# A hand-planned attention and FP4 layer on one core: local attention groups taken as soon as their keys are there, first loads and chains reordered

## The chip, the cores and the metric

One core of a Trainium2 chip. The time is the device time of one execution in microseconds (us); the median of the runs is compared. The engines are TensorE (PE; its weight loads are listed apart as PEld), VectorE (DVE), ScalarE (ACT), GpSimd (POOL) and SyncE (SP, which issues loads and stores).

## The reference, cut to what matters

The input is 2048 tokens of 128 floats. Two attentions run one after the other, and an FP4 feed-forward (FFN) runs beside them on the same normalized input:

```python
xn = layernorm(x)
# global: q = rms(xn) @ g_wq; latent = rms(xn) @ g_kv_down; k = latent @ g_k_up; v = latent @ g_v_up
#         rope, norm per head, causal softmax, @ g_wo
x1 = xn + global_latent_attn(rmsnorm(xn))
# local: 16 heads of 8, 4 key heads, a window of 32 tokens, @ l_wo
a = x1 + local_gqa_attn(rmsnorm(x1))
f = fp4_linear(silu(fp4_linear(xn, w_gate)) * fp4_linear(xn, w_up), w_down)   # blocks of 16, E2M1
out = x + a + f
```

Local attention of a token needs the global attention's result for it and for the 31 tokens before it. The FFN needs only `xn`.

## The kernel before, in words

The tokens are cut into four chunks of 512 (`SIZES`). For each kind of attention and each chunk, two **groups** (`gp`, two key heads each) of **quads** are computed. A quad is four score tiles ("blocks") of up to 512 columns: PE multiplies keys by queries (L1225, L1239; local L1213, L1230), ACT takes the exponential of two blocks at a time (L1175, 128x1024), PE multiplies the result by the values into the one accumulator `o_acc` (L1265), and after a group's last quad DVE transposes and normalizes it (`o_turn`: L1625, L1628, L1637 or L1642). A global group of chunk c has 5, 13, 21 or 29 quads; a local group has one. The ring of exponentials holds 16 blocks.

Around that, each chunk is prepared by a chain (`prep`): norm, transposition (`turn_x`), projection (`proj`, L1331), rope with the norm per head (DVE L1584 to L1611), transposes of queries (`q_turn`, L1688) and keys (`k_turn`, L1361, copied by L1129 or L1666). After a chunk's two global groups come `wo_turn` and `wo` (L1369, L1375), which give `x1` (L1697), and only then can the local chain of that chunk begin. The FFN has a chain of its own: `quant_w`, `quant_x`, gates (L1401, tanh on ACT L1185, products L1760, L1765), `quant_h` (DVE L1467 to L1484, tile `q_tmp`), `turn_h`, `down`.

The order of instructions on PE, ACT and DVE is not written by hand: class `Plan` simulates the engines with assumed durations, when the kernel is built, and takes at each step the item of lowest rank (`RANK`; `RANK_TAIL` once every quad is issued) that is ready. Its results are three fixed lists; the engines then run them with semaphores. A few shared parts: score banks are seven, and in the middle other PE jobs take mostly bank 6; ACT may do copies for DVE (`help_step`) if it isn't much slower than DVE by the constant `HELP_SLOW`; when PE has nothing to do, the plan puts multiplications by the identity there (L1291), whose number it works out from the planned end of the wait:

```python
n = int((t - since - IDLE_END) / IDLE_EACH)        # keep_busy, IDLE_END 0.3, IDLE_EACH 0.22
```

The next group is chosen when all quads of the groups before are issued:

```python
held = k == "local" and left[0][1] >= LATE_LOCAL and self.coming["global"]
if not held:
    found.append((k == "global", left[0]))
...
group = min(found)[1]
```

`LATE_LOCAL` is NC - 3 = 1: local groups of chunks 1, 2 and 3 are held until all global ones are taken; local ones of chunk 0 are not.

All eleven attention weights increment one semaphore, `attn_w_loaded`; PE's first transposition of a weight (`w_turn`, L1304) and DVE's products with the norm weights (`w_q`, `w_local`) wait for all eleven. The x tokens of chunk 0 are one DMA.

Of the kernel before, what the change touches and what calls it, by code (L numbers as in the profile page):

```python
# [14 lines left out]
P = 128  # L15
# [4 lines left out]
RG = 4  # L20
# [26 lines left out]
JOB_BANK, JOB_SLACK = 6, 1.77  # L47
RING, HQ = 16, 3
LOCAL_BUFS = 2
LATE_LOCAL = NC - 3  # L50
# [9 lines left out]
RANK_TAIL = {"turns": 2.6, "between": 0.5, "post": 2.95, "final": 3, "local": 0.72, "local_last": 0.28,  # L60
             "ffn_late": 3, "ffn": 0.1, "downs_held": 1.86, "downs": 1.12, "qk": 2.3, "qk_early": 3, "pv": 0.68,
             "pv_single": 2.96, "pv_lag": 3}
HELP_SLOW = 2.93
SAME_MODE, SCORES_AHEAD, PV_HOLD = 0.92, 0, 6
PE_LATE = 0.23
HELP_LATE, HELP_BUSY = -0.22, 1.23
# [118 lines left out]
def prep(k, c):  # L185
    items = [("norm", k, c), ("turn_x", k, c)] + [("proj", k, c, i) for i in range(n_proj(c))]
    if k == "local":
        items.append(("projv", c))
    return items + [("rope", k, c)] + [
        x for gp in range(GROUP_PAIRS) for x in (("q_turn", k, c, gp), ("k_turn", k, c, gp))]  # L190


def make_chains():
    keys = [x for c in range(NC) for x in prep("global", c) + [("xn", c)]]
    keys[1:1] = [("w_turn",), ("w_q",), ("w_up",)]
# [11 lines left out]
    return {"key_roots": roots["global"], "value_roots": roots["local"], "turns": [], "between": between, "post": post, "local": local, "keys": keys, "ffn": ffn, "downs": downs, "final": final}  # L207
# [70 lines left out]
def steps(item):  # L278
# [25 lines left out]
    if kind == "proj":  # L304
        _, k, c, half = item
        n = min(2, SIZES[c] - 2 * half)
        return [(one(n * (QC + KC)), (), act(n * (QC + KC)))] + [(0.19, (), act(32) + 0.09)] * n
# [23 lines left out]
class Plan:  # L331
# [66 lines left out]
    def pe_ready(self, item):  # L398
        kind = item[0]
        if kind == "w_turn":  # L400
            return WEIGHTS_LOADED
# [8 lines left out]
        if kind == "projv":  # L410
            c = item[1]
            t = max(self.seen("DVE", ("proj", "local", c, i)) for i in range(n_proj(c)))
# [25 lines left out]
    def step_ready(self, item, op, engine):  # L438
        kind = item[0]
        t = self.seen("PE", item) if pe_parts(item) else 0.0  # L440
        if kind == "norm" and item[1] == "global":
            t = X_LOADED[min(item[2], len(X_LOADED) - 1)]
        elif kind == "norm":
            t = self.seen("DVE", ("wo", "global", item[2]))
        elif kind == "xn":
            t = max(self.seen("DVE", ("root", "global", item[1])), self.seen("DVE", ("turn_x", "global", item[1])))
        elif kind == "rope":
            t = self.seen("DVE", ("proj",) + item[1:] + (n_proj(item[2]) - 1,))
        elif kind == "gate":
# [15 lines left out]
        elif kind in ("w_q", "w_local"):  # L465
            t = WEIGHTS_LOADED
# [6 lines left out]
        elif kind == "proj":  # L473
            if engine == "ACT" and item[2]:
                t = max(t, self.seen("DVE", ("rope", item[1], item[2] - 1)))
            if op:
                t = max(t, self.seen("DVE", ("root",) + item[1:3]))
# [6 lines left out]
    def free_bank(self, t):  # L484

        free = [b for b in range(BANKS) if self.bank_free[b] <= t]
        waiting = self.next_block < RG * len(self.quads) and self.scores_left(t) < JOB_SLACK
# [48 lines left out]
    def pe_step(self, t):  # L536
# [6 lines left out]
        if self.quads_done < len(self.quads):  # L543
# [4 lines left out]
            if u is not None and u["n"] < len(self.exp_end):  # L548
                ready = self.exp_end[u["n"]]
                if q.first and q.group:  # L550
                    ready = max(ready, self.op_done.get((("o_turn",) + self.groups[q.group - 1], 0), 1e9) + DVE_SEEN)
# [94 lines left out]
    def pressing(self, name, item, engine):  # L646
# [1177 lines left out]
```

## Time and profile before

| | us |
|---|---|
| median of 3 runs | 341.44 (340.11 to 341.98) |
| the profiled execution | 341.06 |
| its span | 338.3 |
| PE busy (of it idle multiplications) | 324.3 (32.4) |
| ACT busy (of it exponentials) | 296.6 (271.0) |
| DVE busy | 271.2 |
| granted clock of PE, mean | 0.998 |

All times below are from the start of the span. A row of the timeline is: start, duration (of a merged stretch: from its first start to its last end), engine, line, operation, tiles, shapes, count, and in brackets the idle time before it and what ended it. A row of windows is: stretch, its length, then busy time and count of each engine, granted clock, DMA share, GB/s.

### The profile page before, as it was taken

Reading aid. Unit: us, or ns where it says so; the run is one execution under the profiler, and the core shown is the slowest. Engines: PE = TensorE matmul, PEld = TensorE weight load, DVE = VectorE, ACT = ScalarE, POOL = GpSimd, SP = SyncE. Lnnn points to the kernel's source line nnn. Section 1 sums busy time; section 2 is a strip of 40 time slices with the busy share of each in tenths; the row PEclk is TensorE's granted clock in tenths of the full one; section 3 lists DMA queues with packets and bytes.
Section 4 is the critical chain, followed back from the end, with each engine's and each line's share of the span. In section 5 each row is a group of like instructions: output and inputs, shape, how many; then the busy total and the mean of one; then the engine's idle time right before and its main releaser. Section 6 shows DMA issues by size and latency. Waiting matters only on the chain.

```text
span 338.3 us, 10744 instructions
## 1 busy us (share of the span) xinstructions
PE 324.3 (96%) x4510; PEld 166.3 (49%) x4510; DVE 271.2 (80%) x735; ACT 296.6 (88%) x349; POOL 9.6 (3%) x34
## 2 busy tenths in 40 slices
PE   7999999999989999889999999999999999999995
PEld 2545454545534543445445545544445544478554
DVE  2998999999999986798976449725659977399994
ACT  1269989999999999999999999999999999984450
POOL 7300000000000000000000000000000000000000
PEclk9999999999999999999999999999999999999999
DMA  6200000000000000000000000000000000001021
GB/s 190 67 3 2 2 1 5 2 2 2 2 3 3 2 2 0 2 3 4 3 2 0 2 2 2 2 4 2 0 2 2 2 2 3 3 2 35 0 64 31
DMA packets 6676, 3.89 MB, mean 11 GB/s; under 512 B 1062, under 2 KB 6502, under 8 KB 6630
## 3 DMA queue, kind: packets, MB, share of 16 engines
q1 hardware_dynamic: 5766, 2.73, 2.9%
q8 instruction: 35, 0.57, 0.7%
q10 hardware_dynamic: 864, 0.49, 0.5%
q14 instruction: 11, 0.09, 0.1%
HBM read 2.17 MB, written 1.05 MB: 10 GB/s over the span
## 4 chain that ended last, share of the span: by engine, by line
PE 63%; DVE 25%; ACT 7%; issue 4%; POOL 0%; ACTq 0%; DVEq 0%; POOLq 0%
PE o_acc L1265 30%; PE scores L1225 9%; PE scores L1401 7%; ACT probs L1175 6%; PE scores L1291 5%; PE scores L1331 3%; DVE o_sb L1625 2%; PE scores L1420 2%; PE scores L1409 1%; PE scores L1361 1%; DVE QT_local L1688 1%; DVE qs L1467 1%; DVE q_tmp L1475 1%; PE scores L1375 1%; PE scores L1239 1%
## 5 line engine op out<-in xcount | busy, mean ns | idle before, releaser
L1175 ACT ACTIVATE probs<-scores 128x1024 f32<-128x1024 f32 (+1 forms) x295 | 271.0, 1055 | 4.8 <-PE scores L1230 2.5
L1265 PE MATMUL o_acc<-probs,Vg 128*32 128x256 f32 (+1 forms) x2304 | 144.0, 373 | 3.7 <-ACT probs L1175 2.3
L1265 PEld LDWEIGHTS o_acc<-probs,Vg 128*32 128x32 f32 x2304 | 60.9, 109 | 61.1 <-issue 22.2
L1225 PE MATMUL scores<-QT_global,KT_g 32*128 32x512 f16 (+3 forms) x640 | 53.7, 351 | 1.1 <-ACT probs L1175 0.5
L1225 PEld LDWEIGHTS scores<-QT_global,KT_g 32*128 32x128 f16 x640 | 14.3, 91 | 50.8 <-ACT probs L1175 40.0
L1291 PE MATMUL scores<-ident 128*128 128x512 f16 x128 | 32.4, 399 | 2.3 <-POOL ident L1069 1.9
L1760 DVE SCALAR_TENSOR_TENSOR h<-t_gate,scores 128x352 f32<-128x352 f32 x16 | 8.3, 517 | 27.6 <-ACT t_gate L1185 27.6
L1401 PE MATMUL scores<-wguT,xqT 128*128 128x352 f32 x64 | 26.8, 507 | 0.2
L1291 PEld LDWEIGHTS scores<-ident 128*128 128x128 f16 x128 | 12.3, 102 | 16.6 <-issue 3.9
L1765 DVE SCALAR_TENSOR_TENSOR h<-h,scores 128x352 f32<-128x352 f32 x16 | 8.3, 517 | 10.9 <-PE scores L1401 10.4
L1401 PEld LDWEIGHTS scores<-wguT,xqT 128*128 128x128 f32 x64 | 9.7, 188 | 7.3 <-issue 3.6
L1420 PE MATMUL scores<-wdT,hqT 128*128 128x128 f32 (+1 forms) x96 | 13.0, 283 | 0.2 <-DVE hqT L1666 0.2
L1625 DVE STREAM_TRANSPOSE o_sb<-o_acc 128x512 f32<-128x512 f32 x16 | 11.4, 711 | 1.2 <-PE o_acc L1265 0.9
L1420 PEld LDWEIGHTS scores<-wdT,hqT 128*128 128x128 f32 (+1 forms) x96 | 11.4, 191 | 1.7 <-DVE hqT L1666 0.5
L1483 DVE TENSOR_TENSOR q_tmp<-q_tmp 128x704 f32<-128x704 f32 (+3 forms) x15 | 11.7, 777 | 0.2
L1481 DVE TENSOR_TENSOR q_tmp<-q_tmp 128x704 f32<-128x704 f32 (+3 forms) x15 | 11.6, 776 | 0.2
L1688 DVE STREAM_TRANSPOSE QT_local<-q_stack_local 128x512 f16<-128x512 f16 x16 | 10.5, 688 | 0.1
L1239 PE MATMUL scores<-eye,causal 32*128 32x128 f16 x256 | 10.3, 214 | 0.0
L1688 DVE STREAM_TRANSPOSE QT_global<-q_stack_global 128x512 f16<-128x512 f16 x16 | 10.1, 682 | 0.1
L1265 PE MATMUL o_acc<-probs,Vl 128*32 128x128 f32 x256 | 9.1, 276 | 0.8 <-DVE qs L1469 0.4
L1129 ACT COPY attT_local<-scores 128x512 f32<-128x512 f32 x3 | 1.8, 586 | 8.5 <-PE scores L1369 8.5
L1409 PE MATMUL scores<-ident,hq 128*128 128x128 f32 (+1 forms) x48 | 8.2, 286 | 0.5 <-DVE hq L1484 0.4
(195 smaller groups left out, 401.7 us busy)
## 6 DMA issues: line engine op xcount, KB each, us to landing
x_sb<-in_L_attn_hidden SPq DMA_DIRECT2D x4, 256.0 KB, 4.5
out<-x_sb SPq DMA_DIRECT2D x4, 256.0 KB, 2.3
rope_sb<-rope_tables ACTq DMA_DIRECT2D x1, 256.0 KB, 3.7
hq<-in_L_ffn_w_gate SPq DMA_DIRECT2D x1, 176.0 KB
hq<-in_L_ffn_w_up SPq DMA_DIRECT2D x1, 176.0 KB
wd_raw<-in_L_ffn_w_down SPq DMA_DIRECT2D x1, 176.0 KB, 4.8
l_wq_raw<-in_L_attn_l_wq ACTq DMA_DIRECT2D x1, 64.0 KB, 3.5
g_wq_raw<-in_L_attn_g_wq SPq DMA_DIRECT2D x1, 64.0 KB, 3.3
```

What stands on the lines that cost most here:

```text
L1175: nc.scalar.activation(probs[:, slot:slot + nb, 0:wide], scores[:, u["bank"]:u["bank"] + nb, 0:wide], ACT.Exp, scale=EXP_SCALE).then_inc(e ...
L1225: mm = nc.tensor.matmul(scores[:, banks[i], p.col:p.col + p.hi - p.lo], KT["global"][rows[i], p.g, 0, p.k0:p.k0 + P], qt[:, p.lo:p.hi], st ...
L1239: mm = nc.tensor.matmul(scores[:, banks[i], col:col + P], causal[rows[i], :], mine, start=False, stop=last, skip_group_check=True)
L1265: mm = nc.tensor.matmul(o_acc[RQ * i:RQ * (i + 1), lo:hi], v, probs[:, (RG * n + i) % RING, at:at + hi - lo], start=q.first and part == 0 ...
L1291: nc.tensor.matmul(scores[:, bank, :], ident16[:], wide, start=True, stop=True, skip_group_check=True)
L1401: mm = nc.tensor.matmul(b[:, 0:FF], xqT[:, P * (t % XT):P * (t % XT + 1)], wguT[:, FF * m:FF * (m + 1)], start=True, stop=True)
L1409: mm = nc.tensor.transpose(b[0:m, P * a:P * (a + 1)], hq[:, u % HQ, FF * i + P * a:FF * i + P * a + m], ident[:])
L1420: mm = nc.tensor.matmul(b[:, D * i:D * (i + 1)], hqT[0:m, i, a, :], wdT[0:m, a, :], start=a == 0, stop=a == 2)
L1481: return v.tensor_tensor(a, a, c, ALU.add)
L1483: return v.tensor_tensor(a, a, c, ALU.subtract)
L1625: return v.transpose(o_sb[:, 0:P * n], o_acc[:, 0:P * n])
L1688: return v.transpose(QT[k][g][:, c % bufs[k], 0:n], stacked[:, :, P * g:P * (g + 1)])
```

## The change

The held local groups are released: a local group of any chunk is taken as soon as its keys are there, and since `min(found)` prefers it, before a waiting global one. With it come: x of chunk 0 in two halves, the second issued by ACT; three semaphores for the weights in place of one; chains of their own for the key transposes, the first weights and, for global chunk 0 and local chunk 3, the copies of values (`vals`, split off `proj`); small tiles of the norms apart from those of rope (`of_norm`), so that a chunk's norm can run beside the rope before it; until the first quad is issued DVE takes only the chains in `FIRST_CHAINS`; and all ranks and thresholds of the plan are new. In the tail ACT may take steps of the last local chain ahead of exponentials. New waits: rope's squares (they share memory with `k_wide`) wait for the key transposes of the chunk before, since these are no longer in the same chain.

```diff
-JOB_BANK, JOB_SLACK = 6, 1.77
+JOB_BANK, JOB_SLACK = 6, 1.8
-LATE_LOCAL = NC - 3
+LATE_LOCAL = NC
-PATIENCE = {"start": 1.06, "middle": 0.11, "tail": 0.13}
-RANK = {"turns": 1.16, "between": 0.8, "post": 2.15, "final": 2.83, "local": 2.14, "local_last": 2.33,
-        "keys_soon": 0.7, "keys": 1.81, "ffn_late": 1.99, "ffn": 3, "downs_held": 0.97, "downs": 2.14, "qk": 1.42,
-        "qk_early": 2.88, "pv": 2.84, "pv_single": 1.24, "pv_lag": 2.31}
-HELP_SLOW = 2.93
-SAME_MODE, SCORES_AHEAD, PV_HOLD = 0.92, 0, 6
+VALUES_ASIDE = (("global", 0), ("local", NC - 1))
+FIRST_CHAINS = ("keys", "key_roots", "turned_global", "weights", "local")
+PATIENCE = {"start": 0.16, "middle": 0, "tail": 0.25}
+RANK = {"weights": 1.54, "vals": 1.52, "turns": 0.54, "between": 2.24, "post": 2.91, "final": 0.28, "local": 2.9,
+        "local_last": 1.87, "keys_soon": 0.1, "keys": 2.79, "ffn_late": 2.26, "ffn": 2.35, "downs_held": 0.8,
+        "downs": 3, "qk": 1.3, "qk_early": 2.57, "pv": 2.57, "pv_single": 2.48, "pv_lag": 2.98}
+RANK_TAIL = {"vals": 1.56, "turns": 2.81, "between": 0.1, "post": 2.0, "final": 3, "local": 0.48, "local_last": 0.73,
+             "ffn_late": 1.7, "ffn": 3, "downs_held": 1.95, "downs": 1.74, "qk": 2.46, "qk_early": 2.82, "pv": 1.24,
+             "pv_single": 0.54, "pv_lag": 2.48}
+HELP_SLOW = 0.17
+SAME_MODE, SCORES_AHEAD, PV_HOLD = 0.67, 5.61, 7
-FFN_FROM, FFN_TO = 76.59, 118.77
-BLOCK_PACE, KEYS_LEAD = 1.43, 97.94
-X_LOADED = (4.8, 5.6, 6.3, 7.0)
-WEIGHTS_LOADED, FFN_LOADED = 7.0, 9.0
+FFN_FROM, FFN_TO = 108.86, 51.81
+BLOCK_PACE, KEYS_LEAD = 2.05, 80.06
+X_LOADED, HALF_LOADED = (3.1, 6.0, 6.8, 7.6), 3.4
+LATENT_LOADED, WEIGHTS_LOADED, FFN_LOADED = 4.7, {"w_q": 5.4, "w_local": 7.0}, 10.4
...
+        if self.rank is RANK_TAIL and self.help_step(t, 1e9, True):
+            return True
...
+            if not self.units and name not in FIRST_CHAINS:
+                continue
...
-            sp.dma_start(x_sb[:, chunk(0), :], x_v[:, chunk(0), :]).then_inc(x_loaded[0], 16)
-            sp.dma_start(kvd_raw[:], g_kv_down).then_inc(attn_w_loaded, 16)
-            sp.dma_start(kvup[:, 0:KC], g_k_up).then_inc(attn_w_loaded, 16)
-            sp.dma_start(kvup[:, KC:2 * KC], g_v_up).then_inc(attn_w_loaded, 16)
-            sp.dma_start(wq_raw["global"][:], g_wq).then_inc(attn_w_loaded, 16)
-            sp.dma_start(nw["global"][:], norm1_w.rearrange("(d a) -> d a", a=1)).then_inc(attn_w_loaded, 16)
+            sp.dma_start(x_sb[:, 0:SIZES[0] // 2, :], x_v[:, 0:SIZES[0] // 2, :]).then_inc(x_loaded[0], 16)
+            sp.dma_start(kvd_raw[:], g_kv_down).then_inc(latent_w_loaded, 16)
+            sp.dma_start(kvup[:, 0:KC], g_k_up).then_inc(latent_w_loaded, 16)
+            sp.dma_start(wq_raw["global"][:], g_wq).then_inc(query_w_loaded, 16)
+            sp.dma_start(nw["global"][:], norm1_w.rearrange("(d a) -> d a", a=1)).then_inc(query_w_loaded, 16)
...
+            act.dma_start(x_sb[:, SIZES[0] // 2:SIZES[0], :], x_v[:, SIZES[0] // 2:SIZES[0], :]).then_inc(half_loaded, 16)
+            act.dma_start(kvup[:, KC:2 * KC], g_v_up).then_inc(latent_w_loaded, 16)
             act.dma_start(rope_sb[:], rope_tables).then_inc(rope_loaded, 16)
...
-                    pe.wait_ge(attn_w_loaded, 16 * 11)
+                    pe.wait_ge(latent_w_loaded, 16 * 3)
...
-                    dve.wait_ge(attn_w_loaded, 16 * 11)
+                    dve.wait_ge(query_w_loaded, 16 * 2)
```

`keys_soon` is the rank of the next global chunk's chain once the blocks still ahead of it times `BLOCK_PACE` are under `KEYS_LEAD`; `ffn_late` that of the FFN while its done share is under (now - `FFN_FROM`) / (`FFN_TO` - `FFN_FROM`).

## Rows read from the trace of the kernel before

**Rows 1.** The page, busy time, share and instructions of each engine.
```profile
PE 324.3 (96%) x4510; PEld 166.3 (49%) x4510; DVE 271.2 (80%) x735; ACT 296.6 (88%) x349; POOL 9.6 (3%) x34
```

**Rows 2.** Windows; columns PE, PEld, DVE, ACT, POOL, clock, DMA, GB/s.
```profile
24.07:48.98 24.91, 23.76 (x376) 12.46 (x374) 22.71 (x77) 23.27 (x26) 0.00 (x0) 1.00 0.01 2
48.98:120.00 71.02, 68.32 (x1055) 34.22 (x1059) 69.15 (x211) 70.75 (x77) 0.00 (x0) 1.00 0.01 3
120.00:295.60 175.60, 173.01 (x2400) 82.14 (x2392) 124.64 (x290) 174.23 (x203) 0.00 (x0) 1.00 0.01 2
295.60:338.30 42.70, 37.66 (x584) 27.14 (x580) 37.59 (x102) 20.90 (x36) 0.00 (x0) 0.99 0.09 26
```

**Rows 3.** Waits between 49 and 295: total us, times, longest.
```profile
PEld scores L1225 <- ACT probs L1175: 36.9, 91, 0.8
```

**Rows 4.** Timeline of ACT: exponentials, what lies between the first two chunks.
```profile
24.07 18.70 ACT L1175 ACTIVATE probs<-scores 128x1024 f32<-128x1024 f32 x20
...
43.98 1.90 ACT L1136 COPY k_wide_global<-k_stack_global 128x2048 f16<-128x2048 f16 x1 [0.50 <-DVE k_stack_global L1607]
...
48.98 76.45 ACT L1175 ACTIVATE probs<-scores 128x1024 f32<-128x1024 f32 x82 [0.70 <-PE scores L1225]
```

**Rows 5.** Issues of SP (timeline), and DMA issues: KB each, us to landing.
```profile
1.76 0.42 SPq L1041 DMA_DIRECT2D kvup<-in_L_attn_g_k_up  x1
...
3.63 0.43 SPq L1045 DMA_DIRECT2D n2w<-in_L_attn_norm_w  x1
...
kvup<-in_L_attn_g_k_up SPq DMA_DIRECT2D x1, 4.0 KB, 3.5
...
n2w<-in_L_attn_norm_w SPq DMA_DIRECT2D x1, 0.5 KB, 3.4
```

**Rows 6.** Timeline of PE, then of DVE, before the first exponential.
```profile
1.88 6.58 PE L1291 MATMUL scores<-ident 128*128 128x512 f16 x20 [1.88 <-POOL ident L1069]
8.29 0.27 PE L1304 MATMUL scores<-ident,kvd_raw 128*32 128x128 f32 x1
...
10.72 1.54 PE L1331 MATMUL scores<-g_wqkv,xTg 128*128 128x192 f32 x8
...
4.85 0.87 DVE L1501 BATCH_NORM_STATS2 stats<-x_sb 128x6 f32<-128x128 f32 x4 [4.85 <-DMA x_sb<-in_L_attn_hidden]
...
6.03 0.69 DVE L1513 TENSOR_TENSOR xn<-mv,x_sb 128x512 f32<-128x512 f32 x1
...
12.29 0.49 DVE L1666 COPY raw_global<-scores 128x320 f32<-128x320 f32 x1
...
18.45 0.29 DVE L1604 TENSOR_TENSOR rot_b_global<-rot_a_global,ny_global 128x128 f32<-128x128 f32 x1
```

**Rows 7.** Windows, DVE's instructions on tile `q_tmp` alone (quantizing).
```profile
24.07:48.98 24.91, 4.27 (x7) 1.00 0.01 2
295.60:338.30 42.70, 4.51 (x6) 0.99 0.09 26
```

**Rows 8.** Timeline of DVE and ACT after the last global value product.
```profile
295.71 0.72 DVE L1625 STREAM_TRANSPOSE o_sb<-o_acc 128x512 f32<-128x512 f32 x1 [0.66 <-PE o_acc L1265]
...
301.04 0.68 DVE L1697 TENSOR_TENSOR x<-xn,scores 128x512 f32<-128x512 f32 x1
...
317.45 0.28 DVE L1604 TENSOR_TENSOR rot_b_local<-rot_a_local,ny_local 128x128 f32<-128x128 f32 x1
...
330.53 0.72 DVE L1625 STREAM_TRANSPOSE o_sb<-o_acc 128x512 f32<-128x512 f32 x1
...
334.87 0.69 DVE L1700 TENSOR_TENSOR x_sb<-x_sb,scores 128x512 f32<-128x512 f32 x1 [1.65 <-PE scores L1375]
...
307.51 0.42 ACT L1129 COPY raw_local<-scores 128x320 f32<-128x320 f32 x1
...
324.40 3.84 ACT L1175 ACTIVATE probs<-scores 128x1024 f32<-128x1024 f32 x4 [1.52 <-PE scores L1230]
```

**Rows 9.** Groups of DVE's instructions from 295.6 to 338.3.
```profile
L1625 DVE STREAM_TRANSPOSE o_sb<-o_acc 128x512 f32<-128x512 f32 x7 | 5.0, 711 | 0.8 <-PE o_acc L1265 0.7
```

More of the change, by code:

```diff
@@ L185, in prep @@
 def prep(k, c):
[L186 to L190, printed above, removed]
+    halves = range(n_proj(c))
+    items = [("norm", k, c), ("turn_x", k, c)]
+    if (k, c) in VALUES_ASIDE:
+        items += [("proj", k, c, i) for i in halves]
+    else:
+        items += [x for i in halves for x in (("proj", k, c, i), ("vals", k, c, i))]
+        if k == "local":
+            items.append(("projv", c))
+    return items + [("rope", k, c)] + [("q_turn", k, c, gp) for gp in range(GROUP_PAIRS)]
 def make_chains():
     keys = [x for c in range(NC) for x in prep("global", c) + [("xn", c)]]
-    keys[1:1] = [("w_turn",), ("w_q",), ("w_up",)]
+    weights = [("w_turn",), ("w_q",), ("w_up",)]
     between = [x for c in range(NC) for x in (("wo_turn", "global", c), ("wo", "global", c))]
@@ L206, in make_chains @@
     roots = {k: [("root", k, c) for c in range(NC)] for k in ("global", "local")}
-    return {"key_roots": roots["global"], "value_roots": roots["local"], "turns": [], "between": between, "post": post, "local": local, "keys": keys, "ffn": ffn, "downs": downs, "final": final}
+    aside = {f"values_{k}": [("vals", k, c, i) for i in range(n_proj(c))] + [("projv", c)] * (k == "local")
+             for k, c in VALUES_ASIDE}
+    key_turns = {f"turned_{k}": [("k_turn", k, c, gp) for c in range(NC) for gp in range(GROUP_PAIRS)] for k in ("global", "local")}
+    return {**aside, **key_turns, "weights": weights, "key_roots": roots["global"], "value_roots": roots["local"], "turns": [], "between": between, "post": post, "local": local, "keys": keys, "ffn": ffn, "downs": downs, "final": final}
 RSQRT, QUANT_END = 9, 9
@@ L411, in pe_ready @@
             c = item[1]
-            t = max(self.seen("DVE", ("proj", "local", c, i)) for i in range(n_proj(c)))
+            t = max(self.seen("DVE", ("vals", "local", c, i)) for i in range(n_proj(c)))
             if c >= LOCAL_BUFS and self.quads_done <= self.last_quad.get(("local", c - LOCAL_BUFS, GROUP_PAIRS - 1), 1e9):
@@ L549, in pe_step @@
                 ready = self.exp_end[u["n"]]
+                if q.kind == "global":
+                    ready = max([ready] + [self.seen("DVE", ("vals", "global", chunk_of(p.v), (p.v - FIRST[chunk_of(p.v)]) // 2))
+                                           for p in q.pieces[0]])
+                else:
+                    ready = max(ready, self.seen("DVE", ("projv", q.c)))
                 if q.first and q.group:
@@ L652, in pressing @@
             return self.pressing("keys", ("norm", "global", item[2]), engine) + 0.02
+        if name.startswith("values_"):
+            return self.rank["vals"]
+        if name.startswith("turned_"):
+            return self.pressing("keys" if item[1] == "global" else "local", ("rope",) + item[1:3], engine) - 0.02
+        if name == "weights":
+            return RANK["weights"]
         if name == "value_roots":
@@ L707, in help_step @@
             item, op = self.dve_next(name)
-            if item is None:
+            if item is None or last and not (name in ("local", "turned_local") and item[2:3] == (NC - 1,)):
                 continue
@@ L736, in step_made @@
         self.mark("DVE", end, "DVE", item)
-        if pe_parts(item):
+        if item[0] == "vals":
+            self.bank_free[self.bank[("proj",) + item[1:]]] = end
+        elif pe_parts(item) and item[0] != "proj":
             self.bank_free[self.bank[item]] = end
```

96 lines of the change are left out of this document (62 added, 34 removed).

## The prediction

> **What bounds the kernel now.** I read the page first: by busy share PE would be the bound, 324.3 us of 338.3, ahead of ACT with 296.6 [rows 1]. Shares are means over stages, so the windows come next. They show four stages. Before 24.07 no exponential runs: the **head**. From there to 295.60, where the last global value product ends, ACT is busy 70.75 of 71.02 and 174.23 of 175.60 us: the **middle**, bound by ACT, nearly all of it exponentials; only its first part, 24.07 to 48.98, has ACT at 23.27 of 24.91 [rows 2]. From 295.60 to 338.3 DVE leads and ACT is half idle: the **tail**, 42.7 us [rows 2]. PE isn't the bound of the middle although it looks full: the waits show its weight loads standing 36.9 us for ACT to free score banks [rows 3]. DVE has 51 us of slack after 120 (124.64 of 175.60), and almost none from 48.98 to 120 (69.15 of 71.02) [rows 2]. So the time is head + middle + tail, and each has another price list: DMA and a serial chain in the head, one exponential after another in the middle, one chain through DVE in the tail.
>
> **Sum of before.** 24.1 + 271.5 + 42.7 = 338.3, and the execution took 341.06, 2.76 more, which I keep. It lies 0.38 under the median.
>
> **Head.** PE's first weight transposition starts at 8.29. It waits for all eleven weights, the last issued by SP at 3.63 with 3.4 to landing, 7.03 [rows 5]; and it stands behind 20 idle multiplications that run 6.58 us, to 8.46 [rows 6], 0.33 each where the plan reckons 0.22. The projection follows at 10.72, 2.4 later [rows 6]. Now it waits for three small loads. The latest of them, `kvup` of the keys, is issued by SP in third place as before, 1.76 + 3.5 = 5.3 [rows 5]. The idle block shrinks with the planned time: (4.7 - 2.2 - 0.3) / 0.22 = 10, which end at 1.88 + 3.3 = 5.2. So the transposition is at 5.3, and with 1.7 for what follows (of the 2.4, about 0.7 was the wait for the copy of x) the projection could start at 7.0. The norm weight, now issued some 0.9 ahead of 3.63, lands at about 6.1 [rows 5], in time. x isn't late if its halves land before 3.6: the statistics began at 4.85 and the normalized x was written at 6.72 [rows 6], 1.9 later; transposition and copy take about 1.4 more. Bounds for x: SP's third and seventh issues stand 1.87 apart, 0.47 each, so the first is at 0.8; no load of these rows lands under 3.4 after its issue [rows 5] (about 4.1, projection at 7.4), and none of it earlier than before (4.85, projection at 8.1 to 8.3). The ACT queue has two more issues of about 0.45, so its table load and the rope tables come 0.9 later; the tables are needed by rope's second step, about 9, and the copy of x is after 6, both covered; were they not, 0.9. I take the projection at 7.2, 3.5 saved. Values set aside and less FFN on DVE between copy and squares give 0.3, and with `HELP_SLOW` at 0.17 the 1.90 us widening of keys on ACT [rows 4] goes to DVE, which is faster at it but busy, so 0 to 0.9; I take 0.3. First exponential: 24.1 - 3.5 - 0.3 - 0.3 = 20.0; range 19.0 to 21.5.
>
> The Trainium skill, "DMA: Bandwidth & Descriptors", section "Issuing engines are not separate DMA queues", says that starting transfers from several engines saves only the sequencer's issue time. By that rule the two halves of x would end no earlier than the whole did, and the sum below would be 334.3 in place of 333.3. No row of before shows it, as no load was split.
>
> **Middle.** What moves in: local groups of chunks 1 and 2, four quads, eight exponentials. One takes 76.45 / 82 = 0.932 [rows 4]; +7.5. The total of exponentials is unchanged, these eight ran in the tail. PE's part of them fits into the 36.9 us it stood for ACT [rows 3]. What can go: between the exponentials of the first two chunks, 24.07 + 18.70 = 42.77 and 48.98, lie 6.2 us without one [rows 4]. There DVE, not ACT, sets the pace, as chunk 1's keys were not ready; ACT used the time for copies. DVE spent 4.27 us of that stretch quantizing FFN weights [rows 7]. The new ranks put the next keys first (0.1) as long as under 80.06 / 2.05 = 39 blocks are ahead, which chunk 0 satisfies at once. So the gap may shrink by 4.3 plus idle it caused; bounds 0 and 6.2; I take 4.0, the quantizing row. The local groups add four changes of the accumulator's owner between global quads, each with the wait for DVE's 0.71 us transposition [rows 9]; the ring lets ACT run four quads ahead, so I price them together at 1 (0 to 4). The added wait of rope's squares for PE's key transposes has all of PE's queue behind it only once per chunk, and the prior chunk's transposes are long past: nothing; if not, 1. Middle: 271.5 + 7.5 - 4.0 + 1.0 = 276.0, range 273.5 to 280. The last global product ends at 296.0, as before.
>
> **Tail.** It is one chain, and every link of it has a twin that ran less disturbed. Last global accumulator to `x1`: 295.71 to 301.72, 6.0; the same steps at the end, 330.53 to 335.56, 5.0 [rows 8]. `x1` to the copied projection, 301.72 to 307.93, 6.2; with 1.54 for the projection, 0.42 for the copy and 2 for transposing and copying x it is 3.9 [rows 6, 8]. Rope to the key product, 307.93 to 317.45, 9.5; in the head 12.78 to 18.45, 5.7 [rows 6, 8]. From there to the first exponential 6.95; in the head 24.07 - 18.45 = 5.6 [rows 4, 6, 8]. The rest, 324.40 to 338.3, 13.9. Sum 42.6 before, 34.1 without company. The company was: four local `o_turn` (four of the seven 0.71 us transposes alone are 2.8 [rows 9]), the keys and queries of local chunk 2, three final sums, and the last `quant_h`, 4.51 on tile `q_tmp` [rows 7] with its copies. The local parts leave with their quads. The FFN's part leaves only if the FFN ends earlier: its rank is now 2.35 from the start, ahead of keys that aren't urgent (2.79) and of the local chain (2.9), where before it was last (3) until about 77; and DVE has 51 us of slack to hold it. I take 34.5, range 33.5 to 40.
>
> **Sum.** 20.0 + 276.0 + 34.5 = 330.5; + 2.8 = 333.3 us, 7.8 under the profiled one: head -4.1, middle +4.5, tail -8.2. Releasing the local groups by itself is about neutral (+7.5 in the middle against their share of the tail); the gain is the head, the first gap and the FFN's exit.
>
> **Rivals.**
> *The FFN stays in the tail* (its bank 6 is shared with more jobs, PV ranks ahead after a PV): the tail keeps the 4.5 of [rows 7] and 0.5 of copies: 338.3. For it: it lasted to the very end before. Against: an earlier start, the slack.
> *The gap stays*: chunk 1's keys come no sooner in relation to the first exponential: 337.3. For it: PE and DVE latencies in that chain, not only DVE's work. Against: [rows 7].
> *Two queues don't bring x sooner*: x whole at 4.85, projection 1.0 later: 334.3. If the small weights are late as well, at 7.03, 336.8. The Trainium skill's section named above would give the first of these.
> *Starved middle, slower*: FFN ahead of keys on a DVE that was 97% busy from 48.98 to 120 [rows 2]. Keys turn urgent 39 blocks ahead, 19.5 exponentials, 18.2 us; but chunk 1's took 24.9 from the first exponential to its own [rows 2]. If chunks 2 and 3 both start their chain only then, ACT stands 6.7 at each: 333.3 + 13.4 = 346.7. It decides once the gaps at chunk borders exceed the forecast's by 9.5 in all. Against: DVE idles while the FFN waits for tanh, and takes key steps then.
>
> **Chances.** Forecast 0.52, within 329.5 to 336.5; x not sooner 0.10; FFN in the tail 0.13; gap stays 0.12; starved 0.13. Faster or slower by over 0.5% (1.7 us, about what a measurement of this kernel can tell from no change): forecast, x case, most of the FFN and gap cases are faster, 0.81; their mixtures at 340 to 343 and half-starved ones 0.08; slower 0.11. The range, 328.5 to 340.5, takes the FFN and gap cases and low ends of the bounds, and leaves starvation out.
>
> **What would show it.** Right: L1304 near 5.3 and L1331 near 7; first L1175 near 20; local L1213 spread over four places, two quads after 300; less than 3 us without exponentials after chunk 0; `quant_h` over before 290; DVE under 30 busy in a tail of about 34. Wrong: an exponential gap at the later chunk borders; L1467 to L1484 after the last global product; ACT idle above 4 us between 60 and 290.

## The result, and the profile after

The changed kernel is slower by 0.5%: 343.0 us (median of 7 runs, 342.32 to 343.25) against 341.1 for the kernel before (7 runs beside them), ratio 1.0049 with a 95% interval of 1.0034 to 1.0065. The prediction, 333.3 with a range to 340.5, had the wrong sign. Line numbers of the changed kernel are about 50 higher than before: L1224 is the exponential (L1175 before), L1274 and L1288 the global scores, L1262 and L1279 the local ones, L1314 the value product.

The page of the changed kernel, its engines and its chief ACT group (busy and mean ns, then idle time ahead and what ended most of it):

```profile
PE 327.0 (96%) x4516; PEld 166.6 (49%) x4516; DVE 283.8 (83%) x749; ACT 288.6 (85%) x348; POOL 11.2 (3%) x34
...
L1224 ACT ACTIVATE probs<-scores 128x1024 f32<-128x1024 f32 (+1 forms) x308 | 272.4, 1001 | 18.0 <-PE scores L1274 8.4
```

Windows of the same kernel, cut where [rows 2] are: first exponential, chunk 1's first, 120, last global value product, end. Columns: PE, PEld, DVE, ACT, POOL, granted clock, DMA share, GB/s.

```profile
21.98:47.51 25.53, 24.40 (x374) 12.30 (x374) 25.23 (x83) 21.12 (x33) 0.00 (x0) 1.00 0.01 2
47.51:120.00 72.49, 69.28 (x962) 33.16 (x961) 69.33 (x194) 69.62 (x82) 0.00 (x0) 1.00 0.01 2
120.00:303.70 183.70, 181.54 (x2561) 90.09 (x2561) 141.07 (x337) 177.92 (x209) 0.00 (x0) 1.00 0.01 3
303.70:341.20 37.50, 32.09 (x528) 21.43 (x526) 31.16 (x83) 15.59 (x22) 0.00 (x0) 1.00 0.08 23
```

Read against [rows 2], the span of 341.2 is made of a head of 22.0 (24.1 before), a middle of 281.7 (271.5) and a tail of 37.5 (42.7): -2.1 + 10.2 - 5.2 = +2.9. (The time outside the span is 1.9 us in this execution and was 2.8 before, so the time itself grew by 2.1 between the two profiled ones.) The middle is the loss, and its kind is plain: ACT was busy 21.12 + 69.62 + 177.92 = 268.7 in it, before 23.27 + 70.75 + 174.23 = 268.25. ACT has the same work and stands idle 13.1 us, where it stood 3.3. Of the 9.8 more, 2.8 lie ahead of chunk 1's first exponential (25.53 - 21.12 = 4.4 idle, 1.6 before) and 7.0 behind it.

ACT's waits for the global scores (total, times, longest): in the kernel before, 49 to 295; then in the changed kernel, 47 to 303; then the waits of PE's weight loads in the changed kernel.

```profile
ACT probs L1175 <- PE scores L1225: 0.9, 2, 0.7
```

```profile
ACT probs L1224 <- PE scores L1274: 8.4, 18, 2.1
```

```profile
PEld scores L1274 <- ACT probs L1224: 36.5, 88, 0.9
```

The last row answers to [rows 3] and has hardly moved (36.9 before), though PE now delays ACT. So this wait is not a store of spare PE time, as I had used it.

Where the waits lie, on ACT's timeline of the changed kernel (three stretches, at 100, 107 to 112 and 132 to 142):

```profile
100.62 1.94 ACT L1224 ACTIVATE probs<-scores 128x1024 f32<-128x1024 f32 x2 [0.57 <-PE scores L1274]
...
107.07 1.94 ACT L1224 ACTIVATE probs<-scores 128x1024 f32<-128x1024 f32 x2 [0.48 <-PE scores L1274]
...
109.90 1.94 ACT L1224 ACTIVATE probs<-scores 128x1024 f32<-128x1024 f32 x2 [0.57 <-PE scores L1274]
...
134.78 1.94 ACT L1224 ACTIVATE probs<-scores 128x1024 f32<-128x1024 f32 x2 [0.44 <-PE scores L1274]
137.29 1.94 ACT L1224 ACTIVATE probs<-scores 128x1024 f32<-128x1024 f32 x2 [0.57 <-PE scores L1274]
140.16 1.94 ACT L1224 ACTIVATE probs<-scores 128x1024 f32<-128x1024 f32 x2 [0.93 <-PE scores L1274]
```

And PE's timeline of the changed kernel, at 100 and at the last of these places:

```profile
100.19 0.40 PE L1274 MATMUL scores<-QT_global,KT_g 32*128 32x512 f16 x4 [0.40 <-ACT probs L1224]
...
134.35 0.39 PE L1274 MATMUL scores<-QT_global,KT_g 32*128 32x512 f16 x4
134.67 0.55 PE L1458 MATMUL scores<-ident,hq 128*128 128x128 f32 x3
135.06 0.76 PE L1450 MATMUL scores<-wguT,xqT 128*128 128x352 f32 x2
135.74 1.07 PE L1314 MATMUL o_acc<-probs,Vg 128*32 128x256 f32 x16
136.86 0.40 PE L1274 MATMUL scores<-QT_global,KT_g 32*128 32x512 f16 x4
137.19 1.60 PE L1469 MATMUL scores<-wdT,hqT 128*128 128x128 f32 x12
138.72 1.07 PE L1314 MATMUL o_acc<-probs,Vg 128*32 128x256 f32 x16
139.72 0.39 PE L1274 MATMUL scores<-QT_global,KT_g 32*128 32x512 f16 x4
```

From the scores of one quad to those of the next (134.35, 136.86, 139.72) it is 2.5 and 2.9 us, filled with the FFN's transpositions, gate and down products (L1458, L1450, L1469) and one quad of value products. ACT has its quad done in 1.94 and stands. At 100.19 it is another thing: PE itself stands 0.40 until ACT frees a score bank, makes the scores in 0.40, and ACT then has stood 0.57 for them. A quad needs four free banks of the seven. With one held by another job, the next quad's scores wait for one of the present quad's two exponentials; with two held, for both.

The order of instructions is the plan's, made when the kernel is built, and it records which job holds which bank. Quads issued while other jobs hold two or more banks number 5 in the kernel before, 2 of them up to the last global quad, and 13 in the changed one, all up to there: at 8 of these the holders are the FFN's jobs, at 5 the value copies (`vals`), whose bank is kept until they are made. Ten of the 13 lie behind chunk 1's first exponential, and each of the ten is a wait on ACT's timeline, 4.7 us together (3.9 at the FFN's eight). So of the 7.0 us of new idle time there, about two thirds stand at such quads. The rest is spread over smaller waits, and what made each of those was not looked into.

The FFN is what moved in. DVE's time on tile `q_tmp`, by the same stages, in the changed kernel (compare [rows 7]: 4.51 in the tail; before 120 it was 8.79 from 48.98 on):

```profile
47.51:120.00 72.49, 21.08 (x33) 1.00 0.01 2
...
303.70:341.20 37.50, 0.00 (x0) 1.00 0.08 23
```

The local groups did not move as forecast. Windows of PE on the local scores L1262 alone (four products a quad), in the changed kernel:

```profile
240.00:280.00 40.00, 0.79 (x8) 0.20 (x8) 1.00 0.01 2
...
303.70:341.20 37.50, 1.92 (x20) 0.47 (x20) 1.00 0.08 23
```

Two quads run at 242 to 245 (chunk 0's, at 137 before), four from 301.5 to 308.1 (chunks 1 and 2) and two at 326.6 and 328.5 (chunk 3). All but chunk 0's are still at the end. `LATE_LOCAL` permits them earlier, but the rank of the local chain is now 2.9, where it was 2.14 and where a higher number comes later, so their keys are not there. Lists built with the old and the new value of that constant are identical; with the rank at 2.6 and nothing else changed, the plan does put chunk 1's groups ahead of the last global one.

The head of the changed kernel: PE, then DVE (to compare with [rows 6]), then ACT.

```profile
1.87 4.45 PE L1340 MATMUL scores<-ident 128*128 128x512 f16 x10 [1.87 <-POOL ident L1113]
6.11 0.42 PE L1353 MATMUL scores<-ident,kvd_raw 128*32 128x128 f32 x1
```

```profile
3.28 0.87 DVE L1552 BATCH_NORM_STATS2 stats<-x_sb 128x6 f32<-128x128 f32 x4 [3.28 <-DMA x_sb<-in_L_attn_hidden]
...
17.37 0.69 DVE L1670 COPY k_wide_global<-k_stack_global 128x2048 f16<-128x2048 f16 x1
...
19.50 0.68 DVE L1725 COPY KT_g<-scores 128x1024 f16<-128x1024 f16 x1
20.10 2.48 DVE L1747 STREAM_TRANSPOSE QT_global<-q_stack_global 128x512 f16<-128x512 f16 x4
```

```profile
21.98 1.94 ACT L1224 ACTIVATE probs<-scores 128x1024 f32<-128x1024 f32 x2 [2.19 <-PE scores L1288]
...
31.64 11.48 ACT L1224 ACTIVATE probs<-scores 128x1024 f32<-128x1024 f32 x18 [0.34 <-PE scores L1288]
```

### The profile page after: what moved, and what is told of

It reads as the page before. It is cut to its first block, busy times and chain, and to the rows that moved or that the text cites. A ratio compares the mean times of both kernels' runs of the same rounds, so it can differ in the third digit from the quotient of the medians.

```text
span 341.2 us, 10777 instructions
## 1 busy us (share of the span) xinstructions
PE 327.0 (96%) x4516; PEld 166.6 (49%) x4516; DVE 283.8 (83%) x749; ACT 288.6 (85%) x348; POOL 11.2 (3%) x34
## 4 chain that ended last, share of the span: by engine, by line
PE 67%; DVE 20%; ACT 7%; issue 5%; POOL 0%; ACTq 0%; POOLq 0%; DVEq 0%
PE o_acc L1314 31%; PE scores L1274 10%; PE scores L1450 7%; ACT probs L1224 7%; PE scores L1469 3%; PE scores L1380 2%; PE scores L1424 2%; PE scores L1340 2%; PE scores L1458 2%; PE scores L1410 2%; DVE o_sb L1684 1%; DVE QT_global L1747 1%; PE scores L1418 1%; PE scores L1396 1%; PE scores L1368 1%
## 5 line engine op out<-in xcount | busy, mean ns | idle before, releaser
L1224 ACT ACTIVATE probs<-scores 128x1024 f32<-128x1024 f32 (+1 forms) x308 | 272.4, 1001 | 18.0 <-PE scores L1274 8.4
L1314 PE MATMUL o_acc<-probs,Vg 128*32 128x256 f32 (+1 forms) x2304 | 145.1, 373 | 4.5 <-ACT probs L1224 3.1
L1314 PEld LDWEIGHTS o_acc<-probs,Vg 128*32 128x32 f32 x2304 | 60.2, 109 | 61.8 <-issue 25.0
L1274 PE MATMUL scores<-QT_global,KT_g 32*128 32x512 f16 (+3 forms) x640 | 53.7, 351 | 1.8 <-ACT probs L1224 0.6
L1274 PEld LDWEIGHTS scores<-QT_global,KT_g 32*128 32x128 f16 x640 | 14.4, 91 | 51.8 <-ACT probs L1224 41.0
L1340 PE MATMUL scores<-ident 128*128 128x512 f16 x134 | 33.8, 398 | 2.0 <-POOL ident L1113 1.9
L1450 PE MATMUL scores<-wguT,xqT 128*128 128x352 f32 x64 | 26.6, 505 | 0.1
L1469 PE MATMUL scores<-wdT,hqT 128*128 128x128 f32 (+1 forms) x96 | 13.2, 283 | 0.1
L1450 PEld LDWEIGHTS scores<-wguT,xqT 128*128 128x128 f32 x64 | 9.7, 188 | 6.6 <-ACT probs L1224 1.9
L1469 PEld LDWEIGHTS scores<-wdT,hqT 128*128 128x128 f32 (+1 forms) x96 | 11.6, 191 | 2.4 <-issue 0.6
L1725 DVE COPY hqT<-scores 128x256 f32<-128x256 f32 (+1 forms) x32 | 9.6, 338 | 1.4 <-PE scores L1458 1.4
L1288 PE MATMUL scores<-eye,causal 32*128 32x128 f16 x256 | 10.3, 214 | 0.0
L1747 DVE STREAM_TRANSPOSE QT_global<-q_stack_global 128x512 f16<-128x512 f16 x16 | 10.2, 683 | 0.0
L1314 PE MATMUL o_acc<-probs,Vl 128*32 128x128 f32 x256 | 8.6, 275 | 0.8 <-DVE o_sb L1684 0.8
L1458 PE MATMUL scores<-ident,hq 128*128 128x128 f32 (+1 forms) x48 | 8.5, 290 | 0.1
```

The costliest lines, as they stand in the source:

```text
L1224: nc.scalar.activation(probs[:, slot:slot + nb, 0:wide], scores[:, u["bank"]:u["bank"] + nb, 0:wide], ACT.Exp, scale=EXP_SCALE).then_inc(e ...
L1274: mm = nc.tensor.matmul(scores[:, banks[i], p.col:p.col + p.hi - p.lo], KT["global"][rows[i], p.g, 0, p.k0:p.k0 + P], qt[:, p.lo:p.hi], st ...
L1288: mm = nc.tensor.matmul(scores[:, banks[i], col:col + P], causal[rows[i], :], mine, start=False, stop=last, skip_group_check=True)
L1314: mm = nc.tensor.matmul(o_acc[RQ * i:RQ * (i + 1), lo:hi], v, probs[:, (RG * n + i) % RING, at:at + hi - lo], start=q.first and part == 0 ...
L1340: nc.tensor.matmul(scores[:, bank, :], ident16[:], wide, start=True, stop=True, skip_group_check=True)
L1450: mm = nc.tensor.matmul(b[:, 0:FF], xqT[:, P * (t % XT):P * (t % XT + 1)], wguT[:, FF * m:FF * (m + 1)], start=True, stop=True)
```

## The experiments

The ratios are against the kernel before, run beside each batch (340.62, 341.0 and 341.19 us). "Middle" is again first exponential to last global value product.

**1. The new loads with the old order.** The kernel before, its order of instructions kept but for two places, with the changed kernel's loads and semaphores:

```diff
-            sp.dma_start(x_sb[:, chunk(0), :], x_v[:, chunk(0), :]).then_inc(x_loaded[0], 16)
+            sp.dma_start(x_sb[:, 0:SIZES[0] // 2, :], x_v[:, 0:SIZES[0] // 2, :]).then_inc(x_loaded[0], 16)
...
+            act.dma_start(x_sb[:, SIZES[0] // 2:SIZES[0], :], x_v[:, SIZES[0] // 2:SIZES[0], :]).then_inc(half_loaded, 16)
+            act.dma_start(kvup[:, KC:2 * KC], g_v_up).then_inc(latent_w_loaded, 16)
...
     plan = Plan()
+    pe, dve = plan.order["PE"], plan.order["DVE"]
+    pe[0] = ("idle", 10) + pe[0][2:]
+    dve.remove((("quant_w", 0), 0))
+    dve.insert(dve.index((("quant_w", 0), 1)), (("quant_w", 0), 0))
```

> The order of the kernel before, unchanged except that the idle multiplications ahead of the first weight transposition are 10 in place of 20 and DVE's first FFN step comes later; the loads and their three semaphores are those of the change. If the head's gain is real and reaches the end, the first exponential comes at 21.5 to 22.0 in place of 24.07 and the time falls by 2.0 to 2.6 us, to about 338.7. If the engines were waiting for something else later anyway (the keys of chunk 1 through DVE), the gain is lost there and the time is within 0.5 us of before.

Measured: 338.88 us (7 runs), ratio 0.9953 (0.9934 to 0.9972), span 336.5. The first exponential is at 22.34, 1.73 sooner than before (21.5 to 22.0 was expected); the middle is 271.5 and the tail 42.6, as before. What the head gains reaches the end whole. Of all kernels here that do the whole work this is the fastest, ahead of both.

**2 and 3. Less PE work in the FFN**, in the kernel before and in the changed one. The gate and up products cover 88 of their 352 columns, so the FFN's result is left incomplete:

```diff
-                    mm = nc.tensor.matmul(b[:, 0:FF], xqT[:, P * (t % XT):P * (t % XT + 1)], wguT[:, FF * m:FF * (m + 1)],
-                                          start=True, stop=True)
+                    mm = nc.tensor.matmul(b[:, 0:FF // 4], xqT[:, P * (t % XT):P * (t % XT + 1)],
+                                          wguT[:, FF * m:FF * m + FF // 4], start=True, stop=True)
```

> The kernel before, with the gate and up products of the FFN made for 88 of 352 columns (the rest of the bank keeps old numbers, so the FFN's output is wrong); the score bank is held as long as before, and PE has some 32 x 0.44 = 14 us less to do, nearly all of it between 120 and 295. If ACT bounds the middle of the kernel before, as I predicted, the time falls only by the idle time ACT has there, 0 to 2 us. If PE bounds it as well, it falls by more than 4.

> The same cut in the changed kernel. There ACT stands idle 13.1 us in the middle against 3.3 before. If the cause is PE's time (the FFN's PE work that moved in from the tail), 14 us less of it takes most of the 9.8 us away: 334 to 337. If the cause is that two or three of the seven score banks are held by jobs while PE wants four for a quad, the holds stay as long as their readers on ACT and DVE, and less than 4 us go: 339 or more.

Measured: 338.86 (4 runs), 0.9922 (0.9893 to 0.9952), and 341.28 (8 runs), 1.0021 (1.0007 to 1.0035): less than its own full version by 1.8 us (by the ratio, 2.7) and 1.7 (by the two ratios, 1.0). A window of the changed kernel with narrow products, its middle:

```profile
21.52:301.70 280.18, 265.34 (x3896) 135.38 (x3895) 235.30 (x612) 268.10 (x321) 0.00 (x0) 1.00 0.01 3
```

PE is busy 265.3 us in this middle, as much as in the kernel before (23.76 + 68.32 + 173.01 = 265.1 [rows 2]), and ACT still idles 280.2 - 268.1 = 12.1, not 3.3. In the full changed kernel PE is busy 24.40 + 69.28 + 181.54 = 275.2 in the middle, 10.1 more than before, and the middle is 10.2 longer, which looks like PE's time. It isn't: without those 10 us the middle is still 280.2, 8.7 over the 271.5 of the kernel before. The amount of PE work is not what makes the changed kernel's middle long.

In this middle PE now has time in hand: ahead of global scores it stands 4.4 us in 15 waits for ACT to free banks (0.6 in 2 in the full changed kernel), while ACT still stands 7.7 us in 15 waits for those scores (8.4 in 18).

**4. The release alone.** The kernel before with one constant changed; there the local rank is 2.14, so their keys do come:

```diff
-LATE_LOCAL = NC - 3
+LATE_LOCAL = NC
```

> The kernel before with LATE_LOCAL = NC and nothing else: the release alone, with ranks under which the local keys of chunk 1 are there early. The plan takes local chunk 1 ahead of the last global group and replans all that follows. By my prediction the release alone is neutral: within 2 us of before. The other theory: what leaves the tail has to be done in a middle that has no room, and the last global value product comes later by more than the tail loses: slower by 5 us or more, with the last global product past 305.

Measured: 354.12 (2 runs), 1.0393 (1.0366 to 1.042). The last global value product ends at 311.2 (295.6 before), the tail is 40.8 (42.7). Waits of ACT in this kernel:

```profile
ACT probs L1175 <- PE o_acc L1265: 4.7, 3, 3.9
```

Both local groups of chunk 1 now come ahead of the second and last global group of chunk 3, those of chunk 2 do not; the middle grows by 15.7 and the tail gives back 1.9. The lists differ in more than these groups, so the price of the release by itself is better read from 7 and 8.

**5. Other jobs held to one score bank**, the changed kernel:

```diff
-JOB_BANK, JOB_SLACK = 6, 1.8
+JOB_BANK, JOB_SLACK = 6, 9
```

> The changed kernel with JOB_SLACK = 9 in place of 1.8: while global groups are left, jobs other than scores may use bank 6 alone. Bank theory: with no second bank held, ACT's idle time from the first exponential to the last global value product falls from 13.1 us to under 6, and that stretch from 281.7 to about 270 to 273; but the FFN, confined to one bank, no longer fits there, its last quantization moves from about 245 to the end, and the whole is far slower, over 365. If instead ACT still idles 10 us or more, second banks were not what starved it.

Measured: 375.56, 1.1014 (1.0966 to 1.1061). Windows:

```profile
21.75:47.50 25.75, 23.81 (x371) 12.48 (x371) 24.21 (x81) 20.88 (x26) 0.00 (x0) 1.00 0.01 2
47.50:120.00 72.50, 68.54 (x971) 32.07 (x970) 55.87 (x163) 70.40 (x79) 0.00 (x0) 1.00 0.01 2
120.00:291.90 171.90, 164.86 (x2282) 76.27 (x2280) 107.94 (x246) 170.53 (x192) 0.00 (x0) 1.00 0.01 2
291.90:373.80 81.90, 73.32 (x905) 45.85 (x903) 73.45 (x195) 25.84 (x42) 0.00 (x0) 1.00 0.05 14
```

Quads with two or more banks held fall from 13 to 3, two of them the first two quads. Behind 47.5 ACT's idle time falls to 2.1 + 1.4 = 3.5 from 8.7, and the middle to 270.1. My figure for the whole, under 6, was missed: 4.9 of 8.3 lie ahead of 47.5, which this edit doesn't touch. The FFN pays: it lasts to 358, in a tail of 81.9. That supports the banks as the cause, but doesn't isolate them, as the FFN has also left the middle in part (ACT's work there is 261.8 in place of 268.7).

**6, 7 and 8. No FFN**, in the kernel before, in the changed one, and in the changed one with local groups held back as before. With the FFN gone the plan has the local keys in time, so that here the release takes effect (the local groups of chunk 1 ahead of the second global one of chunk 2, those of chunk 2 ahead of that of chunk 3). The output lacks the FFN. The line that matters, of several:

```diff
-    downs = [x for u in range(NT // 2) for x in (("turn_h", u, 0), ("turn_h", u, 1), ("down", u))]
+    ffn, downs = [], []
```

and in the third

```diff
-LATE_LOCAL = NC
+LATE_LOCAL = NC - 3
```

> The kernel before without the FFN (neither its products nor its quantization is made; the output lacks it), planned anew by the same rules. It prices the FFN in that schedule. With ACT the bound of the middle, tanh (5.6 us of ACT) and the FFN's part of the tail (4.5 to 6 us) are all it costs: 328 to 332.

> The changed kernel without the FFN, planned anew; here the local groups of chunks 1 and 2 do come ahead of the last global ones, so it shows the release at work. If what cost 10 us in the middle was making room for the FFN, ACT's idle time in the middle is under 5 us here, and the time is 326 to 332.

> The same as the one before it with LATE_LOCAL = NC - 3: no FFN, local groups of chunks 1 to 3 held. Against its twin it is the release alone, with nothing else in the tail. My prediction's claim: the release is neutral, within 2 us. Other theory: held groups keep ACT and DVE busy while the chain of the last local chunk runs, which costs nothing there and 7.5 us in the middle; then held is faster by 3 us or more.

Measured: 330.55, 330.64 and 323.35 us; ratios 0.9694 (0.9652 to 0.9735), 0.9696 (0.9655 to 0.9738) and 0.9482 (0.9441 to 0.9523). Windows of the kernel before without FFN:

```profile
24.96:120.00 95.04, 92.25 (x1426) 47.06 (x1429) 86.47 (x269) 92.71 (x104) 0.00 (x0) 1.00 0.01 2
120.00:286.30 166.30, 141.43 (x2253) 61.11 (x2247) 45.57 (x118) 165.76 (x183) 0.00 (x0) 1.00 0.01 3
286.30:328.40 42.10, 36.89 (x540) 22.62 (x536) 30.62 (x81) 14.10 (x21) 0.00 (x0) 1.00 0.07 20
```

of the changed kernel without FFN, released:

```profile
22.13:120.00 97.87, 94.74 (x1471) 48.20 (x1471) 87.50 (x276) 93.63 (x103) 0.00 (x0) 1.00 0.01 2
120.00:292.40 172.40, 148.60 (x2470) 67.69 (x2467) 53.29 (x134) 169.78 (x184) 0.00 (x0) 1.00 0.02 7
292.40:328.70 36.30, 30.70 (x296) 16.46 (x292) 25.32 (x68) 5.81 (x7) 0.00 (x0) 0.98 0.03 8
```

and held:

```profile
21.73:120.00 98.27, 95.14 (x1477) 48.51 (x1477) 87.50 (x276) 93.93 (x104) 0.00 (x0) 1.00 0.01 2
120.00:283.20 163.20, 137.94 (x2201) 59.78 (x2200) 44.50 (x114) 162.65 (x178) 0.00 (x0) 1.00 0.01 4
283.20:321.40 38.20, 32.41 (x520) 20.85 (x520) 31.00 (x79) 15.24 (x23) 0.00 (x0) 0.99 0.08 23
```

Of experiment 7's expectations the time came true and the idle time did not: ACT idles 4.2 + 2.6 = 6.9 in the middle, where under 5 was expected; held, it is 4.9, so part of it is the release.

Two things follow. The release costs 7.3 us: the middle goes from 261.5 to 270.3, of which 263.4 - 256.6 = 6.8 is ACT's work that came in and 2.0 idle, the head is 0.4 longer, and the tail gives back 1.9. In that tail ACT loses 9.4 us of work and the end comes only 1.9 sooner: with nearly all exponentials gone the last local chain still takes 36.3 us.

And the FFN can be priced in each kernel, the released groups playing no part in the changed one, so that the held version is its twin:

| | middle without FFN | with FFN | ACT's added work | ACT's added idle | tail without, with |
|---|---|---|---|---|---|
| before | 261.3 | 271.5 | 9.8 | 0.4 | 42.1, 42.7 |
| changed | 261.5 | 281.7 | 12.1 | 8.2 | 38.2, 37.5 |

Before, the FFN costs 10.2 us, nearly all of it its own work on ACT, and the part of it in the tail costs 0.6. In the changed kernel it costs 20.2, 8.2 of it an ACT that waits. The other edits together (loads, order in head and tail), read from 6 against 8, are worth 7.2: 3.2 in the head, 3.9 in the tail, nothing in the middle. (Some of the 3.2 is the plan's: without the FFN the old kernel's first exponential comes at 24.96, 0.9 later than with it.) These are prices between plans made anew, not between single edits.

**9. Fewer idle multiplications.** Experiment 1 with 6 of them in place of 10:

```diff
-    pe[0] = ("idle", 10) + pe[0][2:]
+    pe[0] = ("idle", 6) + pe[0][2:]
```

> The first experiment's kernel with 6 idle multiplications ahead of the first weight transposition in place of 10. There they ended at 6.3, while the last of the three small weights had landed at about 4.6: the first ones take 0.44 us each, not 0.33. If they are what held the transposition, it comes at about 4.8, the first projection 1.0 to 1.4 us earlier than 8.77, and the time falls by about 1.2 to 337.7. If PE's colder start or the copy of x takes the gain back, the time stays at 338.9.

Measured: 340.06 (12 runs), 0.997 (0.9951 to 0.9988). The gain of 1.2 on experiment 1 did not come. Whether 6 are worse than 10 is not shown: the median is 1.2 over experiment 1's, but the two were measured beside different runs of the kernel before, and the intervals of their ratios (0.9934 to 0.9972 there) overlap. PE's timeline:

```profile
1.88 2.74 PE L1300 MATMUL scores<-ident 128*128 128x512 f16 x6 [1.88 <-POOL ident L1076]
4.59 0.40 PE L1313 MATMUL scores<-ident,kvd_raw 128*32 128x128 f32 x1
6.75 0.43 PE L1317 MATMUL scores<-kvup,kvdT 32*128 32x64 f32 x2 [1.76 <-DVE kvdT L1720]
...
8.53 2.73 PE L1340 MATMUL scores<-g_wqkv,xTg 128*128 128x192 f32 x8
```

and windows of the same kernel (the clock is the last but two):

```profile
5.00:10.00 5.00, 3.13 (x14) 2.47 (x15) 4.03 (x20) 1.52 (x2) 3.73 (x15) 0.87 0.95 230
10.00:15.00 5.00, 5.00 (x20) 2.61 (x20) 3.67 (x11) 1.53 (x4) 2.54 (x7) 0.79 0.30 68
```

PE's first transposition starts 1.5 sooner (6.12 in experiment 1), but DVE, which has its own fixed order, takes the copy behind it at 6.42 (6.58 there), so PE stands 1.76 us and only 0.2 is gained. Then the granted clock falls to means of 0.87 and 0.79, between its levels of 1.2 and 2.4 GHz, and the projection takes 2.73 us where it took 1.54. Experiment 1 shows 1.00 in both windows. Which of the two, the shorter block or the wait, let the clock fall was not separated. Nor does the fall explain the time: the mean clock of the whole execution is 0.992 or 0.993 in 5 of the 12 runs, the profiled one among them, and at least 0.999 in 7, and the spans are alike (337.4 in the 5, median 337.6 in the 7).

**10. More PE work in the kernel before**, gate and up products made twice:

```diff
+                    for _ in range(2):
+                        mm = nc.tensor.matmul(b[:, 0:FF], xqT[:, P * (t % XT):P * (t % XT + 1)],
+                                              wguT[:, FF * m:FF * (m + 1)], start=True, stop=True)
```

> The kernel before with each gate and up product of the FFN made twice into the same bank: 32 x 0.59 = 19 us more for PE, all else the same. My prediction had 36.9 us of slack on PE in the middle; then the time rises by under 5 us. If PE is as much the bound of the middle as ACT, it rises by 12 to 19.

Measured: 357.81, 1.049 (1.0459 to 1.0522), 16.6 us more. A window of this kernel, its middle, and ACT's waits from 49 to 313:

```profile
24.26:313.00 288.74, 282.75 (x3888) 140.75 (x3886) 216.61 (x576) 271.17 (x305) 0.00 (x0) 1.00 0.01 2
```

```profile
ACT probs L1175 <- PE scores L1225: 13.9, 30, 1.2
```

PE had no 37 us to spare in this order of instructions; it had next to nothing. The middle of the kernel before is in balance: 9 us of PE work less gain 1.8 (experiment 2; 2.7 by its ratio), and 17.7 us more in the middle (282.75 busy, 265.1 before) cost 16.6. Two things limit this: the lists were not made anew for the longer products, and a product made twice also holds its score bank longer, which this run does not set apart. The Trainium skill, "Perfetto Trace Analysis", section "Identifying the Most-Contended Engine", says that matmul busy time doesn't tell how near the engine is to its limit, and to take the share of weight loads and the share of peak arithmetic instead. The first was 49% in the kernel before [rows 1] and by itself would have promised room; the second was not worked out. Here the added-work run decides, and the busy share of 96% was the nearer sign.

## Why the prediction was wrong, step by step

The step that failed first is "PE isn't the bound", on which the FFN's entry into the middle was priced at nothing; it measured 8.2 us of idle ACT. Between the forecast of 333.3 and the profiled 343.1 lie 9.8 us: head 2.0, middle 5.7, tail 3.0, less 0.9 outside the span, where I had kept 2.8 and the execution has 1.9.

**"PE isn't the bound", its 36.9 us of waits as room: wrong, and the root of the miss.** The waits of weight loads for a free score bank end when ACT frees it; they overlap PE's other work and stayed at 36.5 in a kernel in which ACT starved. Experiment 10 shows no room. With PE in balance with ACT, what counts beside the amount of work is the spacing of the scores on PE, and I priced all that moves into the middle by ACT's and DVE's busy time only.

**Middle, +4.5 forecast, +10.2 measured.** The term +7.5 for the released exponentials did not come, as the release had no effect. The term -4.0 for the first gap failed: the stretch without exponentials went from 6.2 to 4.4 us (43.1 to 47.51), and the whole stretch from the first exponential to chunk 1's own went from 24.9 to 25.5, as chunk 0's exponentials now have pauses of their own (2.2 us less of ACT's work, 2.8 more idle). The quantizing that was to make room did not leave either: DVE spends 5.11 us on `q_tmp` in that stretch, where it spent 4.27 [rows 7], and is busy 25.23 of 25.53. The term that was missing is the FFN: its exit from the tail was booked as a gain, and its entry into the middle at nothing, on DVE's 51 us of slack. DVE did hold it. The price came on PE and the score banks: 8.2 us of ACT idle (table above), 3.9 of it at quads where the FFN's jobs hold two or more banks. That PE's time alone isn't it, experiment 3 shows; that held banks have a part, the waits at 100.19 and 100.62, experiment 5 and the plan's record support, but no run changes the banks alone, and at 140.16 it is rather the row of down products between two quads. My own bounds for the middle's terms added up to 272.8 to 284, not to the stated 273.5 to 280; 281.7 lies inside them, but through none of those terms.

**"The release by itself is about neutral": wrong.** Where it takes effect it costs 7.3 (7 against 8), and 13.5 in the kernel before with its FFN (4), where only chunk 1's groups moved. The +7.5 in the middle was about right (6.8 measured); the return in the tail was not, 1.9. Held groups fill time in which ACT has nothing else to do, while the last local chain runs.

**Tail, 34.5 forecast, 37.5 measured.** Link by link, forecast and measured: accumulator to `x1` 5.0 and 7.0, to the copied projection 3.9 and 4.85, rope 5.7 and 5.6, to the first exponential 5.6 and 6.3, the rest 13.9 and 13.8. The rope link fell from 9.5 to its twin in the head, as forecast. The first link kept its company: the four local quads stayed, with two of their 0.72 us transpositions on DVE, and so did two of the FFN's copies (0.61, at 305.33). And the FFN's exit was worth less than the 4.5 + 0.5 of rival one: in the kernel before, a tail without FFN at all is 0.6 shorter (experiment 6). So nearly all of the tail's gain is order, not the FFN (3.9 of it without any FFN, 6 against 8).

**Head, 4.1 forecast, 2.1 measured.** The idle block was to end at 5.2, at 0.33 us each. It ended at 6.3: 20 of them took 6.58 us [rows 6], but the first ten take 4.45 of it, so the second ten 2.13. That is 1.1 of the miss: the projection starts at 8.31, not 7.2. From there to the first product of rope it is 7.9 us (7.7 before), where I had booked 0.3 less for the values set aside; and from there to the first exponential 5.7 (5.6), where I had booked 0.3 less for the widening of the keys. DVE does that and a copy now (17.37 and 19.50), ahead of the query transposes, and what ACT no longer has to do is only just made up for.

**x in halves: right.** The first exponential is 1.73 sooner by the loads and the shorter idle block alone (experiment 1). The statistics began at 3.28, 1.6 sooner. The halves landed 2.5 and 2.8 us after their issue, where the whole took 4.1, and the small weights came 2.4 to 2.9 after theirs (3.4 to 3.8). (My 336.8 for late small weights was added wrongly: at 7.03 they are 1.7 later than at 5.3, which gives about 335.) The rival by the Trainium skill, "DMA: Bandwidth & Descriptors", section "Issuing engines are not separate DMA queues", by which x would be no sooner, did not hold here; whether the second queue or the smaller first load did it was not separated.

**Rivals.** The starved middle was the right family, at 0.13: slower, through an ACT that waits for scores. Its mechanism was not: I had it at the chunk borders, through late keys. It came mostly inside the chunks, through PE and its banks. The sign "ACT idle above 4 us between 60 and 290" was the one that told: 8.5 us, where it was 1.5. Of the signs of being right, the FFN's quantizing did end before 290 (at 244), and it brought nothing. No rival held the case that `LATE_LOCAL` is without effect because the local chain's rank keeps its keys late, though it is a rival of the kind that asks whether a change does what it says, and 2.9 stood in the diff.

## What to carry to other kernels

A wait of one engine for another to free a buffer is not that engine's slack: before booking work into it, double such work once in the kernel as it is and read the time. Work that is moved out of a tail is worth only what the tail's last chain was delayed by (0.6 here, not the 5 us of its busy time), and work moved into a balanced middle costs the gaps it makes between the feeds of the bounding engine, not just its busy time. When an edit permits something earlier, check that what it needs is made earlier too.

## What the runs showed of the hardware

The records of the first idle multiplications after the start are 0.63 us long (128x512), those of later ones 0.38, while the granted clock reads 1.00 from 2 to 5 us; from the ends of the blocks, the first ten take 4.45 and the next ten 2.13 (the changed kernel and the one before). With 6 in place of 10 ahead of the weights, and a wait of 1.76 us behind them, the granted clock of the profiled execution fell to means of 0.87 and 0.79 in the next two stretches of 5 us, and the projection took 2.73 us in place of 1.54 (experiment 9); the time of the whole did not follow the clock from run to run. 256 KB of x as two loads from two engines had landed some 3.5 us after the start, where one load had taken to 4.85.
